# The inputs of the last attention, produced in one stage instead of five

**Profile.** The page is one execution under the profiler, slowest core; times in us unless marked ns, Lnnn a source line. Parts: engine busy times, 40 slices in busy tenths (PEclk is TensorE's granted clock), DMA queues, the critical chain, the costliest instruction groups (busy, mean ns, idle before and its releaser), DMA issues. The chain is left out here.

```text
span 1378.1 us, 15030 instructions; the slowest of 8 cores (1346.7 to 1378.1 us)
## 1 busy us (share of the span) xinstructions
PE 1074.4 (78%) x4843; PEld 534.3 (39%) x4843; DVE 837.4 (61%) x2079; ACT 488.9 (35%) x702; POOL 314.1 (23%) x213
## 2 busy tenths in 40 slices
PE   3957478676767877977859997999848999658987
PEld 2212123223444644645412333676613333422336
DVE  4799887996666724716678982322366685345405
ACT  3735132332301232133323665334313456411233
POOL 0068497983003612500310000000010000100000
PEclk9668679998558978878857998899955688855558
DMA  2356376662200000001442100000251100004000
GB/s 75 99 153 155 104 183 189 198 196 90 105 0 34 1 0 0 0 1 44 149 123 52 36 2 9 1 0 1 91 160 36 36 19 2 3 20 95 1 2 4
DMA packets 27595, 85.07 MB, mean 62 GB/s; under 512 B 6014, under 2 KB 12030, under 8 KB 26462
## 3 DMA queue, kind: packets, MB, share of 16 engines
q1 hardware_dynamic: 27134, 82.94, 21.6%
q10 hardware_dynamic: 384, 1.18, 0.4%
HBM read 77.54 MB, written 4.52 MB: 60 GB/s over the span
## 5 line engine op out<-in xcount | busy, mean ns | idle before, releaser
L662 DVE TENSOR_TENSOR_SCAN scratch<-psum,scratch 128x1024 f32<-128x1024 f32 x64 | 144.9, 2279 | 5.7 <-POOL scratch L583 3.9
L528 ACT ACTIVATE psum<-weights,small 128x1024 f32<-128x1024 f32 x64 | 71.5, 1118 | 166.3 <-DVE scratch L662 166.3
L1462 ACT ACTIVATE scratch<-psum 128x1024 f32<-128x1024 f32 (+1 forms) x96 | 88.6, 953 | 112.8 <-PE psum L1419 68.7
L405 PE MATMUL psum<-products,constants 128*128 128x512 f32 x176 | 101.9, 718 | 16.0 <-DVE products L670 16.0
L2334 DVE SCALAR_TENSOR_TENSOR x_stream<-psum,expert_weights,x_stream 128x128 f32<-128x128 f32 x192 | 54.0, 344 | 98.7 <-PE psum L2246 87.3
L2246 PEld LDWEIGHTS psum<-weights,scratch 128*128 128x128 f32 x832 | 102.0, 196 | 20.2 <-issue 14.1
L2246 PE MATMUL psum<-weights,scratch 128*128 128x128 f32 x832 | 105.9, 282 | 1.3 <-DVE expert_weights L2167 0.5
L1488 DVE TENSOR_REDUCE small<-psum 128x1 f32<-128x512 f32 x128 | 85.0, 686 | 23.9 <-PE psum L1398 23.0
L1398 PE MATMUL psum<-weights 72*128 72x512 bf16 (+3 forms) x192 | 67.4, 409 | 34.7 <-DMA weights<-k_parts 30.9
L2291 ACT ACTIVATE scratch<-psum,weights 128x512 f32<-128x512 f32 x80 | 55.0, 687 | 88.0 <-PE psum L2231 88.0
L2231 PE MATMUL psum<-scratch,weights 128*128 128x512 f32 (+1 forms) x192 | 76.1, 544 | 3.9 <-ACTq L2277 2.2
(11 more groups left out here) (379 smaller groups left out, 2001.3 us busy)
## 6 DMA issues: line engine op xcount, KB each, us to landing
normed<-bc_rows SPq DMA_DIRECT2D x43, 512.0 KB, 5.2
normed_again<-bc_rows SPq DMA_DIRECT2D x31, 512.0 KB, 5.8
normed_t<-bc_rows SPq DMA_DIRECT2D x10, 512.0 KB, 7.1
weights<-in_retention SPq DMA_DIRECT2D x1, 5068.5 KB, 18.4
weights<-in_gated_layer SPq DMA_DIRECT2D x1, 5036.5 KB, 18.4
weights<-in_wide_experts SPq DMA_DIRECT2D x1, 4193.0 KB, 17.4
k_parts<-scratch SPq DMA_DIRECT2D x18, 128.0 KB, 2.7
scratch<-q_parts SPq DMA_DIRECT2D x8, 288.0 KB
```

The source lines that it names most:

```text
L405: ins = nc.tensor.matmul(c.bank(SUM_BANK + g), c.ident, read[:, dve_before(m) % 2, g * GRP:(g + 1) * GRP], start=False, stop=m % NSTATE == ...
L528: nc.scalar.activation(decay[m % 2], delta[b][:, k, :], ACT.Exp, scale=neg_a[:, k, n:n + 1]).then_inc(s_dec, 1)
L662: nc.vector.tensor_tensor_scan(state[:, m % DEPTH, :], decay[m % 2], inp[:, m % DEPTH, :], 0.0, ALU.mult, ALU.add).then_inc(s_st, 1)
L1462: nc.scalar.activation(room_of(n, t)[:, 2 * pair:2 * pair + 2, 0:w], c.psum[:, first:first + 2, 0:w], ACT.Exp, scale=SCORE_SCALE).then_inc ...
```

**Timings so far.**

- median of 3 runs: 1368.38 us (1365.04 to 1381.91)
- the profiled execution, its own time: 1380.09 us
- span of the profiled core (slowest of 8: 1346.7 to 1378.1 us): 1378.1 us
- PE busy over the span: 1074.4 us (78%)
- DVE busy over the span: 837.4 us (61%)
- ACT busy over the span: 488.9 us (35%)
- the five stages, from their first product (1201.42 us) to the first row score (1249.85 us): 48.43 us

**Reference program.**

```python
h = rmsnorm(x, ln1_w)
q = (h @ Wq + bq).reshape(batch, seq, NQ, HD)
k = (h @ Wk + bk).reshape(batch, seq, NKV, HD)
v = (h @ Wv + bv).reshape(batch, seq, NKV, HD)
q = rmsnorm(apply_rope(q, cos, sin), qn_w)
k = rmsnorm(apply_rope(k, cos, sin), kn_w)
...
scores = jnp.einsum('bthd,bshd->bhts', q, k) / np.sqrt(HD)
scores = jnp.where(causal[None, None], scores, -jnp.inf)
attn = jax.nn.softmax(scores, axis=-1)
out = jnp.einsum('bhts,bshd->bthd', attn, v)
```

**Modification.** The five functions' work is put in one stage with one barrier at its end. The reciprocal of the key norms is taken on 128 x 256 instead of 64 x 512 elements. The values of four token tiles share one bank of PSUM, and the bias is added to it by one product 512 wide, two in all instead of eight. The queries are stored with part and row in another order, so that one load brings all three parts of a head group, and a group takes four loads instead of six. Temporary tiles lie where the attention's weights will be. The order of the instructions on every engine is fixed by hand as the diff shows.

```diff
+def store_own(eng, dram, part, src):
+
+    dst = bass.AP(dram.tensor, part * HD_ * HEADS * OWN, [[OWN, HEADS], [HEADS * OWN, HD_], [1, OWN]])
+    return eng.dma_start(dst, src)
+
+
+def load_own(eng, g, dram_q, dram_k, q_buf, k_buf, sem):
+
+
+    rows = HD_ * PARTS
+    src = bass.AP(dram_q.tensor, g * HG * OWN, [[HEADS * OWN, rows], [0, PARTS], [1, HG * OWN]])
+    eng.dma_start(q_buf[0:PROD_ROWS, :], src).then_inc(sem, 16)
+    for i in range(PARTS):
+        src = bass.AP(dram_k.tensor, g * HG * SEQ, [[HEADS * SEQ, rows], [1, HG * SEQ]])
+        eng.dma_start(k_buf[i * rows:(i + 1) * rows, :], src).then_inc(sem, 16)
+
+
+def own_inputs_stage(c, name, w, own, k_t, q_t, own_t, copies, k_parts, q_parts, rest, squares, v_all, load):
+
 
 
 
     nc = c.nc
+    R, HALF, QW = OWN_ROWS, GRP // 2, OWN // 2
+    KEYS, Q = (0, 1), 2
+    view = [grp(k_t, 0), grp(k_t, 1), q_t]
+    parts = [[grp(x, g) for x in k_parts] for g in KEYS] + [q_parts]
+    sq = [grp(squares, 0), grp(squares, 1), squares[:, TOK:TOK + OWN]]
+    left = [grp(rest, 0), grp(rest, 1), rest[:, TOK:TOK + OWN]]
+    bank = [c.bank(0), c.bank(2), c.bank(5)[:, 0:OWN]]
+    partner_bank = [c.bank(1), c.bank(3), c.bank(5)[:, OWN:2 * OWN]]
+    spread_bank = [c.bank(2), c.bank(3), c.bank(5)[:, 0:OWN]]
+    cos_part = [c.prod[:, 0:GRP], c.prod[:, GRP:2 * GRP], c.prod[:, 0:OWN]]
+    sin_part = [c.prod[:, 2 * GRP:3 * GRP], c.prod[:, 3 * GRP:4 * GRP], c.prod[:, 2 * GRP:2 * GRP + OWN]]
+    cos = [grp(w["cos"], 0), grp(w["cos"], 1), own["cos"]]
+    sin = [grp(w["sin"], 0), grp(w["sin"], 1), own["sin"]]
+    key_sums, own_sums = c.bank(0)[:, 0:HALF], c.bank(1)[0:64, 0:QW]
+    key_std, key_recip = c.scratch_end[:, 0:HALF], c.scratch_end[:, HALF:2 * HALF]
+    own_std, own_recip = c.scratch_end[0:64, 2 * HALF:2 * HALF + QW], c.scratch_end[0:64, 3 * HALF:3 * HALF + QW]
+    picked = [c.bank(4)[:, 0:OWN], c.bank(4)[:, OWN:2 * OWN], c.bank(4)[:, 0:OWN]]
+    V_BANK, IN_BANK = 6, NT // 2
+    names = ("projected banks_read turned squared keys_summed queries_summed key_std query_std key_recip query_recip spread scaled "
+             "high_ready rest_ready middle_ready low_ready picked copied cleared tokens_projected")
+    with c.stage(name, names) as (block, sems):
+        (s_pe, s_rd, s_turn, s_sq, s_ksum, s_qsum, s_kstd, s_qstd, s_krec, s_qrec, s_spr, s_done,
+         s_high, s_rest, s_mid, s_low, s_pick, s_copy, s_clr, s_v) = sems
+
         @block.sync
         def _(sp):
             c.clear(sp)
+            for n, part in ((0, 0), (1, 0), (0, 1), (1, 1), (0, 2), (2, 0), (1, 2), (2, 1), (2, 2)):
+                sp.wait_ge((s_high, s_mid, s_low)[part], n + 1)
+                if n in KEYS:
+                    store_part(sp, c.dram_k, part, n * GRP, parts[n][part]).then_inc(c.stored, 16)
+                else:
+                    store_own(sp, c.dram_own_q, part, parts[n][part]).then_inc(c.stored, 16)
+                c.stores += 16
+            sp.wait_ge(c.stored, c.stores)
+            load(sp)
 
         @block.tensor
         def _(pe):
+            def project(n, weight, partner, moving):
+                nc.tensor.matmul(bank[n], w[weight], moving, start=True, stop=True)
+                nc.tensor.matmul(partner_bank[n], w[partner], moving, start=True, stop=True).then_inc(s_pe, 1)
+
+            def values(b):
+                nc.tensor.matmul(c.bank(V_BANK + b), c.ident[0:1, 0:1].to_broadcast([1, P]), w["bv"].unsqueeze(1).to_broadcast([1, IN_BANK, P]),
+                                 start=True, stop=False, skip_group_check=True)
+                for x in range(IN_BANK):
+                    t = b * IN_BANK + x
+                    ins = nc.tensor.matmul(c.bank(V_BANK + b)[:, x * P:(x + 1) * P], c.ht[:, t * P:(t + 1) * P], w["wv"],
+                                           start=False, stop=True, skip_group_check=True)
+                ins.then_inc(s_v, 1)
+
+            for n in KEYS:
+                project(n, "wk", "wk_partner", grp(c.ht, n))
             for t in range(NT):
+                ins = nc.tensor.matmul(picked[0][:, t * R:(t + 1) * R], c.nb[:, t, :], own["chosen"], start=True, stop=True)
             ins.then_inc(s_pick, 1)
+            pe.wait_ge(s_sq, 2)
+            for x in range(2 * len(KEYS)):
+                ins = nc.tensor.matmul(key_sums[32 * x:32 * (x + 1), :], w["head_sum"], squares[:, x * HALF:(x + 1) * HALF], start=True, stop=True)
+            ins.then_inc(s_ksum, 1)
+            pe.wait_ge(s_copy, 1)
+            project(Q, "wq", "wq_partner", own_t)
+            pe.wait_ge(s_krec, 1)
+            for n in KEYS:
+                for x in range(2):
+                    at = 2 * n + x
+                    ins = nc.tensor.matmul(spread_bank[n][:, x * HALF:(x + 1) * HALF], w["head_spread"][:, at * P:(at + 1) * P], key_recip, start=True, stop=True)
+                ins.then_inc(s_spr, 1)
+            values(0)
+            pe.wait_ge(s_sq, 3)
+            for x in range(2):
+                ins = nc.tensor.matmul(own_sums[32 * x:32 * (x + 1), :], w["head_sum"], sq[Q][:, x * QW:(x + 1) * QW], start=True, stop=True)
+            ins.then_inc(s_qsum, 1)
             for k, (src, _) in enumerate(copies):
                 for t in range(NT):
                     row, tile = t % SHARE * R, t // SHARE
+                    ins = nc.tensor.matmul(picked[k + 1][row:row + R, tile * P:(tile + 1) * P], own["chosen"], src[:, t, :], start=True, stop=True)
+            ins.then_inc(s_pick, 1)
+            pe.wait_ge(s_qrec, 1)
+            for x in range(2):
+                ins = nc.tensor.matmul(spread_bank[Q][:, x * QW:(x + 1) * QW], w["head_spread"][0:64, x * P:(x + 1) * P], own_recip, start=True, stop=True)
+            ins.then_inc(s_spr, 1)
+            values(1)
 
         @block.scalar
         def _(act):
+            def square(n):
+                act.wait_ge(s_turn, n + 1)
+                nc.scalar.activation(sq[n], view[n], ACT.Square).then_inc(s_sq, 1)
+
+            def high(n):
+                act.wait_ge(s_done, n + 1)
+                nc.scalar.activation(parts[n][0], view[n], ACT.Copy).then_inc(s_high, 1)
+
+            def middle(n):
+                act.wait_ge(s_rest, n + 1)
+                nc.scalar.activation(parts[n][1], left[n], ACT.Copy).then_inc(s_mid, 1)
+
+            def values(t):
+                act.wait_ge(s_v, t // IN_BANK + 1)
+                src = c.bank(V_BANK + t // IN_BANK)[:, t % IN_BANK * P:(t % IN_BANK + 1) * P]
+                nc.scalar.activation(v_all[:, :, t, :, 0:HD_], src.rearrange("p (g h v) -> p g h v", g=HEADS // HG, h=HG), ACT.Copy)
+
+            square(0)
+            square(1)
             act.wait_ge(s_pick, 1)
+            nc.scalar.activation(own_t, picked[0], ACT.Copy, scale=w["ln1_w"]).then_inc(s_copy, 1)
+            act.wait_ge(s_ksum, 1)
+            nc.scalar.activation(key_std, key_sums, ACT.Sqrt, scale=1.0 / 8, bias=c.rms_eps[:, 0:1]).then_inc(s_kstd, 1)
+            square(Q)
+            high(0)
+            high(1)
+            middle(0)
+            act.wait_ge(s_qsum, 1)
+            nc.scalar.activation(own_std, own_sums, ACT.Sqrt, scale=1.0 / 8, bias=c.rms_eps[0:64, 0:1]).then_inc(s_qstd, 1)
+            middle(1)
+            act.wait_ge(s_clr, 2)
+            for t in range(IN_BANK):
+                values(t)
+            high(Q)
+            middle(Q)
+            act.wait_ge(s_pick, 2)
             for k, (_, dst) in enumerate(copies):
+                nc.scalar.activation(flat(dst), picked[k + 1], ACT.Copy).then_inc(s_copy, 1)
+            for t in range(IN_BANK, NT):
+                values(t)
 
         @block.vector
         def _(dve):
+            def rotate(n, bias, partner_bias):
+                dve.wait_ge(s_pe, n + 1)
+                nc.vector.scalar_tensor_tensor(out=cos_part[n], in0=bank[n], scalar=w[bias], in1=cos[n], op0=ALU.add, op1=ALU.mult)
+                nc.vector.scalar_tensor_tensor(out=sin_part[n], in0=partner_bank[n], scalar=w[partner_bias], in1=sin[n], op0=ALU.add, op1=ALU.mult).then_inc(s_rd, 1)
+
+            def scale(n, gain):
+                dve.wait_ge(s_spr, n + 1)
+                nc.vector.scalar_tensor_tensor(out=view[n], in0=view[n], scalar=w[gain], in1=spread_bank[n], op0=ALU.mult, op1=ALU.mult).then_inc(s_done, 1)
+
+            def remainder(n):
                 dve.wait_ge(s_high, n + 1)
+                nc.vector.tensor_tensor(left[n], view[n], parts[n][0], ALU.subtract).then_inc(s_rest, 1)
+
+            def low(n):
                 dve.wait_ge(s_mid, n + 1)
+                nc.vector.tensor_tensor(parts[n][2], left[n], parts[n][1], ALU.subtract).then_inc(s_low, 1)
+
+            nc.vector.memset(v_all, 0.0).then_inc(s_clr, 1)
+            rotate(0, "bk", "bk_partner")
+            dve.wait_ge(s_clr, 1)
+            nc.vector.memset(v_all[:, :, :, :, HD_:HD_ + 1], 1.0).then_inc(s_clr, 1)
+            rotate(1, "bk", "bk_partner")
+            dve.wait_ge(s_kstd, 1)
```

(104 more changed lines are left out.)

**Outcome.** New time over old: 0.9873, so faster.

The merged kernel took 1350.85 us in the median (1346.82 to 1356.26, 4 runs) against 1367.68 us (4 runs). The ratio is 0.9873, with a 95% interval of 0.9837 to 0.9909: 1.3% faster, 16.8 us by the medians. Executions in which one die ran disturbed are left out of every ratio and median.

The account below looks back on a forecast made before the run. No engine was taken as full; latency and order bound the 48.43 us from first product to first row score. The laid-out chain put row scores near 1235.3 instead of 1249.85, 14.5 us less: 1354 us, range 1345 to 1363.

Parts of the forecast that it names:

- Latency and order set the time here, and about 14.5 us come out: First product to first row score (48.43 us): no engine full; row scores begin near 1235.3 instead of 1249.85, 14.5 us less.
- The four barriers are removed: Between the old stages: the new stage removes four barriers and takes the values out of the chain; no separate size given.
- The laid-out chain: Merged stage from 1201.4: key reciprocal near 1215.2, key scales by 1218, query scale near 1225.4, last low part near 1227.5.
- the last low part: End of the query split, the third bf16 part of the queries: forecast ready near 1227.5 in a stage starting at 1201.4.
- the assumed half clock: PE in the merged stage: half clock throughout, the first half of the values taking about 4.6 us.
- The values hold up the query sums: PE's queue in the merged stage: first half of the values, about 4.6 us, precedes the query sums; query scale near 1225.4.
- Four loads are issued faster than six, and landing takes as long as before: 5.9 us in all: First group's loads: four issue in 2.6 us instead of six in 3.8; landing takes some 3.3 us, as before.
- The attention behind is unchanged and keeps its half clock: After the first row score: attention unchanged at half clock; SP's shorter issue of later groups is off its path.

**Why the prediction was right, and where its steps were off.**

The forecast was 1354 us, 14.5 us less, all of it between the first product and the first row score. The merged kernel took 1350.85 us, 16.8 less, inside the range of 1345 to 1363. **The main cause of the gain is the new order of the work, not the removed barriers and not the cheaper pieces.** In one stage the keys' chain (project, turn, square, sum, reciprocal, scale, split, store) runs without waiting for the picks, the queries or the values, and each part is stored as it comes, so the first load is issued 23.8 us after the first product instead of 41.4. The five old stages with all the cheaper pieces but not merged still took 46.1 us of the old 48.4 and 0.9974 of the whole time; merged, the stretch took 32.1 us. Putting only the picks (the products that copy a core's own rows) and the clearing of the value buffer back in front cost 8.6 of the 16.3 us: 5.7 by the later start of the key rotation, and most of the rest by TensorE's clock, which fell to half in the longer gap. The clock is a part of the gain in the merged kernel too: the one core that lost it, from 10.6 to 20.8 us after the first product, had a stretch 3.5 us longer than core 0, which kept it.

Point by point:

- *Latency and order set the time here, and about 14.5 us come out.* Right: the stretch gave 16.3 us in the median of the cores, 13.0 on the slowest core of the profiled execution.
- *The four barriers are removed.* They are worth little by themselves: 0.3 us from the last work of one stage to the first of the next, so 1.3 us for four.
- *The laid-out chain.* The forecast had the last low part at 26.1 us after the first product. It came at 24.9 us on the slowest core and at 21.4 us on core 0. Most of the error, 3.5 of the 4.7 us on core 0, is the assumed half clock: the forecast gave the first half of the values 4.6 us, and it took 2.2 us at the full clock that most cores kept, 4.1 us on the core that had lost it.
- *The values hold up the query sums.* This step was wrong for seven cores of eight. With the values moved behind the queries the first load came no earlier at full clock (24.0 to 24.3 us against 23.7 to 24.1): ScalarE's and VectorE's own queues, in which key parts stand ahead of the query's root and reciprocal, hold the queries. Where the clock was at half while the values ran, on one core, the step was right: ScalarE waited 2.57 us for the query sums behind them, against 0.48 us on core 0 at full clock.
- *Four loads are issued faster than six, and landing takes as long as before: 5.9 us in all.* This was the term that was mis-sized, and the saving had the wrong sign. Issuing did get faster, 2.2 to 2.4 us against 3.5 to 3.8, but what follows the last issue took 5.7 us on core 0 instead of the 3.3 forecast. From first load to first row score it is 8.2 us on four loads where the kernel before has 7.0 on six. With six put back into the merged kernel it returned to 7.0, and with four put into the old five stages it rose to 8.4. The first packet starts 1.6 to 2.0 us after the first issue instead of 0.9 to 1.0, which is 0.7 of the difference. For the rest there are two rivals that were not separated: the order and shape of the loads, and the next head group's loads, which are issued 3.8 us after the first load and go through the same queue. The Trainium skill, in "DMA: Bandwidth & Descriptors", section "Anatomy of one DMA", says of transfers issued from GpSimd that the fixed cost lies in completion and not in setup. The transfers here are issued from SP, and for them the trace shows the larger part ahead of the data: of the 2.06 us of the last query store on core 0, from the start of its issue to its landing, 1.26 us pass before its first packet starts and about 0.4 us behind the start of its last.
- *The attention behind is unchanged and keeps its half clock.* It did: on core 0 its row scores spread over 54.6 us in both kernels, at a granted clock of 0.50. Behind it 1.1 us were given back, which the forecast did not have: in the last experts the clock rose from half to full later on most cores (0.71 of full speed in a window of 10 us where core 0 had 0.87 before). Both cases occur with and without the change: the one execution of the kernel before had a core with 128.3 us behind the first row score (0.87) and one with 129.9 (0.71), and the merged kernel with six loads had two cores at 128.2 to 128.3 us. Whether the change makes the later case more frequent can't be said from one profile of each kernel.

The loads took 2.3 us more than forecast and the first of them came 4.3 us earlier than forecast, mostly by the clock. That the sum came out closer than its terms is luck: the misses cancelled in part.

**What to carry to other kernels.**

Before merging stages, read for each border who waits for whom: a border costs 0.3 us here, but the key rotation behind the picks lost 5.7 us, scaled keys that waited for the queries' scaling 4.1 us, and stores left to the stage behind 3.0 us. Put ahead of the critical chain nothing that it doesn't need, and put that work into the gaps in which TensorE would idle, where it also helps to keep the clock. Count a batch of loads by when the last one lands, not by how many issues it takes: the batch with two issues fewer was 1.1 us slower here.

**What the runs showed of the hardware that was not expected.**

- The same program at the same point ran at full clock on 7 cores and at half clock on one, after gaps of the same length (1.80 us idle ahead of the key sums on both). What told the cores apart is when the clock had risen: 3.9 to 5.1 us after the first product on the seven, 3.8 on the one. The kernels with six loads and with the values last fit: of their 16 cores the ten on which it rose at 3.9 to 5.1 us kept it through the spreads, and the six on which it rose at 3.8 or at 5.4 to 5.9 us lost it. The Trainium skill, in "TensorE: Matmul & The Clock Gate", section "The HAM clock gate", says that the window over which activity is watched runs freely and doesn't start with the kernel's work; these cores agree with that. In this stretch the two levels are 3.5 us apart, and with six loads put back 4 of 8 cores had lost the clock somewhere in it.
- With one load of 72 rows that brings all query parts and goes first, the group's last load landed later than with three loads of 24 rows between the key loads: 8.2 us against 7.0 from first issue to row score, with the same bytes. Of this, 0.7 us pass before the first packet. Why the rest stays open: the next group's loads also come earlier, and no run separates the two.
